# A six-stage decoder kernel: the last stage's weights and rows are loaded during the stage before it

## The chip, the core and the metric

The kernel runs on one core of a Trainium2 chip. One program computes a whole decoder pass. The metric is the device time of that program in microseconds (us); lower is better.

## The reference, cut to what matters

`x` is (8, 256, 256): 8 sequences of 256 rows of 256 floats. Six layers follow one another, each of the form `x = layernorm(x + layer(x))`: gated linear attention, cross attention over a context of 1601 rows, grouped experts, rotary attention, memory attention and a routed feed-forward layer. The change touches the last two.

```python
# memory attention: every sequence against its own context c (8, 1601, 256)
scores  = einsum('bsd,bmd->bsm', x, c) / sqrt(256)
scores  = where(mask[:, None, :], scores, -1e30)
readout = einsum('bsm,bmd->bsd', softmax(scores), c)
...
# routed feed-forward: E = 8 experts' places, K = 2 picks a row, CAP = 64 places each;
# all experts share the same weights, so the layer is computed for every row once
logits = x @ router_w.T ; probs = softmax(logits) ; top_p, top_i = top_k(probs, 2)
pos    = place of the row among those that picked the same expert; keep = pos < CAP
h      = gelu(x @ w1.T + b1, approximate=False) @ w2.T + b2       # 256 -> 1024 -> 256
out    = sum over the two picks of where(keep, h, 0) * top_p
```

## The kernel before

Each stage is a function that writes out one program for each engine; semaphores join them. At a stage's end all engines meet at a barrier, and the rows go through memory on the chip's HBM (`rows`) from one stage to the next. Products in f32 precision are made from f16 halves: a tensor is split into a "hi" part (the f16 rounding, on ScalarE) and a "lo" part (the rest, on VectorE or GpSimd), and each product is three f16 matmuls (hi·hi, hi·lo, lo·hi).

**The memory stage** (`memory_stage`, from L1739). SyncE loads for each sequence its rows, keys, mask and values, two sequences ahead. All engines follow one written-out order in slots `q`; a tile of 128 rows takes 4 slots (`SLOTS`), a sequence 8, so the last sequence has q = 56 to 63. In a slot TensorE transposes a chunk of probabilities (`turn`, L1930, which waits for the exponentials of its tile), makes scores for the tile after (`scores`, L1920) and multiplies a chunk two slots older with the values (`mix`, L1942). ScalarE makes the exponentials once a tile (`exp`, L1989), evicts each transposed chunk as hi (`probs_hi`, L1999), and in each slot also splits a chunk of the next sequence's keys or values (L1974, L1983); the last sequence has no next one. GpSimd makes their lo parts (L1847, L1857) and a few small operations a tile. SyncE stores each sequence as it is done (`store_x`, L121).

**Route** (`routed_stage`, from L2696). The rows come as 8 sequences of two tiles, then as 4 pairs of sequences (`PAIRS`). Before the change its order is:

- SyncE loads all at the stage's start, one issue after the other: sequence 0, the router's weights, sequences 1 to 7 (L2754), `b1`, `b2` (L2761, L2762), `w1` in two halves (L2764), `w2` (L2765).
- TensorE, for each sequence: `turn` (L2796), four 128x128 f32 transposes into one of four PSUM banks; and one sequence behind it `logits` (L2805), eight f32 matmuls of 8 columns. Before the first `logits` it waits for all three small loads (`small_loaded`, 16 * 3). After the last it waits for the whole of `xT_lo`, and goes on to the main loop.
- ScalarE, `turned`: it copies each transposed sequence as f32 for the logits (L2868, three buffers, so sequence i waits for `logits(i - 3)`), and as f16 hi (L2869). VectorE makes its lo (L2907). Then ScalarE makes w1's hi halves (L2873) and VectorE their lo halves (L2913), waits for all logits, shifts them (L2994 to L2996), ScalarE takes their exponentials (L2892), and VectorE picks two places a row (`picks`).
- The main loop counts q = 8p + f, with p the pair and f one of 8 chunks of 128 hidden units. `hidden(q)` (L2817) is six matmuls of 512 columns into one of three PSUM banks (`HBANKS`), so `hidden(q)` waits for the second Gelu of chunk q - 3. `gelu(q)` on ScalarE reads the bank twice: L2880 writes f32, L2884 writes f16 hi and frees the bank (`hT_hi`). Between chunk 1 and chunk 2 it makes w2's hi part (L2898). VectorE makes the hidden lo. From q = 8 on TensorE adds to each `hidden` a `down` (L2837), twelve matmuls of 256 columns of the pair before; `ranks` (L2825) stand at q = 8. Its last eight steps are `down` alone, and a last normalisation and store end the kernel.

Of the kernel before, what the change touches and what calls it, by code (L numbers as in the profile page):

```python
# [25 lines left out]
P = 128  # L26
# [1712 lines left out]
def memory_stage(k, x_in, x_out, ctxT_in, ctx_in, mask_in):  # L1739
# [51 lines left out]
    with nc.Block() as block:  # L1791
        @block.sync
        def _(sp):
# [23 lines left out]
            values(1)  # L1817
            for i in range(B):
                if i + 2 < B:
# [8 lines left out]
                    values(i + 2)  # L1828
                if i >= 1:
                    s.store_x(sp, i - 1)  # L1830
            s.store_x(sp, B - 1)
            sp.wait_ge(s.xo_stored, 16 * (B + 1))

        @block.gpsimd
        def _(pool):
# [39 lines left out]
            for q in range(FIRST, LAST):  # L1875
# [84 lines left out]
        def _(act):  # L1960
# [45 lines left out]
            for q in range(FIRST, LAST):  # L2006
# [689 lines left out]
def routed_stage(k, x_in, x_out, router, w1, b1, w2, b2):  # L2696
# [13 lines left out]
    rw, b1_s, b2_s = s.sb("rw", [P, DC, E]), s.sb("b1", [P, FC]), s.sb("b2", [P, D])  # L2710
    w1_in, w2_in = s.sb("w1_in", [P, DC, F]), s.sb("w2_in", [P, FC, D])
    w1_p = [s.sb(f"w1_{part}", [P, DC, F], F16) for part in ("hi", "lo")]
    w2_p = [s.sb(f"w2_{part}", [P, FC, D], F16) for part in ("hi", "lo")]
    x_all, z_all = s.sb("x_all", [P, NT, D]), s.sb("z_all", [P, NT, D])
# [17 lines left out]
    x_in_tiles = x_in.rearrange("(t p) d -> p t d", p=P)  # L2732
    out_tiles = x_out.rearrange("(t p) d -> p t d", p=P)
    x_here = [s.sem(f"x_here{i}") for i in range(B)]
    w1_loaded = [s.sem(f"w1_loaded{h}") for h in range(2)]
    (small_loaded, w2_loaded, const_ready, xT_f_ready, xT_hi, xT_lo, lg_ps, w1_hi, w1_ready, w2_hi, w2_ready,
     shifted, exps_ready, picked, rank_ps, ch, h_ps, h_ready, hT_hi, hT_lo, y_ps, weighed, base_ready, z_ready, bn_made,
     mv_made, ve_made, rstd_made, rows_ready, rows_stored) = (s.sem(n) for n in (
        "small_loaded", "w2_loaded", "const_ready", "xT_f_ready", "xT_hi", "xT_lo", "lg_ps", "w1_hi", "w1_ready",
# [8 lines left out]
    halves = [slice(h * HALF, (h + 1) * HALF) for h in range(2)]  # L2748

    with nc.Block() as block:  # L2750
        @block.sync
        def _(sp):
            def rows_in(i):
                sp.dma_start(x_all[:, i * ST:(i + 1) * ST, :], x_in_tiles[:, i * ST:(i + 1) * ST, :])\  # L2754
                  .then_inc(x_here[i], 16)

            rows_in(0)
            sp.dma_start(rw[:], router.rearrange("(c p) n -> p c n", p=P)).then_inc(small_loaded, 16)
            for i in range(1, B):
# [29 lines left out]
        def _(pe):  # L2789
# [52 lines left out]
            for i in range(B):  # L2842
                turn(i)
                if i == 1:
                    pe.wait_ge(small_loaded, 16 * 3)
                if i >= 1:
                    logits(i - 1)
            logits(B - 1)
            pe.wait_ge(const_ready, 1)
            pe.wait_ge(xT_lo, B)  # L2850
            for q in range(QS + FC):
                p, f = divmod(q, FC)
                if p < PAIRS:
                    hidden(p, f)
                if q == FC:
# [6 lines left out]
        def _(act):  # L2862
# [26 lines left out]
            weights_hi(0)  # L2889
# [223 lines left out]
```

## Time and profile before

| | |
|---|---|
| median of 3 runs | 3105.64 us (3103.76 to 3105.76) |
| the profiled execution | 3106.02 us, of which the span is 3104.2 us |
| busy share of the span | TensorE 92%, VectorE 71%, ScalarE 59%, GpSimd 62% |
| memory stage, first load issued to Route's first issue | 2771.35 to 2980.78 us of the span |
| Route, first issue to the end | 2980.78 to 3104.2 us |
| mean granted TensorE clock | 0.967 of full speed |

Times of the trace count from the start of the span. "Granted clock" is a share of 2.4 GHz; it takes only 1.00 (2.4 GHz) and 0.50 (1.2 GHz), and a value between them is a mean over a stretch in which it changed. In a timeline a bracket tells how long the engine had been idle and what ended it. A row that merges x8 instructions gives the time from the first one's start to the last one's end; matmuls overlap, so steps between starts are the better price of one.

### The profile page before, as it was taken

Reading aid. Unit: us, or ns where it says so; the run is one execution under the profiler, and the core shown is the slowest. Engines: PE = TensorE matmul, PEld = TensorE weight load, DVE = VectorE, ACT = ScalarE, POOL = GpSimd, SP = SyncE. Lnnn points to the kernel's source line nnn. Section 1 sums busy time; section 2 is a strip of 40 time slices with the busy share of each in tenths; the row PEclk is TensorE's granted clock in tenths of the full one; section 3 lists DMA queues with packets and bytes.
Section 4 is the critical chain, followed back from the end, with each engine's and each line's share of the span. In section 5 each row is a group of like instructions: output and inputs, shape, how many; then the busy total and the mean of one; then the engine's idle time right before and its main releaser. Section 6 shows DMA issues by size and latency. Waiting matters only on the chain. (4 is left out here: it accounts for less than half of the span.)

```text
span 3104.2 us, 64985 instructions
## 1 busy us (share of the span) xinstructions
PE 2841.3 (92%) x21844; PEld 2007.9 (65%) x21844; DVE 2199.3 (71%) x6549; ACT 1831.1 (59%) x4198; POOL 1920.8 (62%) x1834
## 2 busy tenths in 40 slices
PE   7889989989989989989999989958699999968979
PEld 6747757757757757757757757736366667745666
DVE  4567777767767767767767767735588888865646
ACT  6746646646646646646646646536377777755643
POOL 2358768768768768768768667604466666628711
PEclk8999999999999999999999999979899999989979
DMA  4017627627627627627627626531255444544420
GB/s 147 28 28 141 106 52 141 110 45 142 110 44 144 110 43 143 111 42 143 112 43 142 116 39 120 104 119 32 51 83 88 92 86 90 86 136 155 156 67 28
DMA packets 794888, 293.15 MB, mean 94 GB/s; under 512 B 720945, under 2 KB 768569, under 8 KB 794557
## 3 DMA queue, kind: packets, MB, share of 16 engines
q1 hardware_dynamic: 794558, 288.98, 46.6%
q8 instruction: 179, 2.93, 0.4%
q14 instruction: 151, 1.23, 0.1%
HBM read 100.13 MB, written 12.58 MB: 36 GB/s over the span
## 5 line engine op out<-in xcount | busy, mean ns | idle before, releaser
L1042 PE MATMUL ps<-cross_pT_sb,cross_v_sb 128*128 128x256 f16 (+1 forms) x4992 | 701.0, 273 | 4.6 <-DVE cross_pT_sb L1257 4.6
L1144 ACT ACTIVATE cross_sc_sb<-cross_sc_sb,cross_nmx_sb 128x1024 f32<-128x1024 f32 (+1 forms) x512 | 493.6, 964 | 201.3 <-DVE cross_nmx_sb L1282 199.1
L892 POOL TENSOR_TENSOR cross_stage_sb<-cross_sc_sb,cross_stage_sb 128x1024 f16<-128x1024 f32 x256 | 545.5, 2131 | 20.5
L1042 PEld LDWEIGHTS ps<-cross_pT_sb,cross_v_sb 128*128 128x128 f16 (+1 forms) x4992 | 471.5, 98 | 120.2 <-DVE cross_pT_sb L1257 5.9
L1277 DVE CUSTOM_DVE_ANT_0 cross_sc_sb<-ps,cross_mask_sb,cross_nm_sb 128x512 f32<-128x512 f32 (+1 forms) x768 | 451.8, 588 | 58.0 <-PE ps L1004 56.3
L890 POOL CAST cross_stage_sb<-cross_sc_sb 128x1024 f16<-128x1024 f32 x256 | 265.3, 1036 | 344.8 <-ACT cross_sc_sb L1144 344.1
L1257 DVE TENSOR_TENSOR cross_pT_sb<-ps,cross_pT_sb 128x512 f16<-128x512 f32 (+1 forms) x512 | 248.9, 486 | 159.3 <-ACT cross_pT_sb L1127 159.3
L1004 PE MATMUL ps<-cross_kT_lo_sb,cross_qT_hi_sb 128*128 128x512 f16 (+1 forms) x1024 | 342.6, 335 | 0.0
L1004 PE MATMUL ps<-cross_kT_hi_sb,cross_qT_hi_sb 128*128 128x512 f16 (+1 forms) x1024 | 340.7, 334 | 0.8 <-DVE cross_nm_sb L1277 0.8
L1004 PE MATMUL ps<-cross_kT_hi_sb,cross_qT_lo_sb 128*128 128x512 f16 (+1 forms) x1024 | 341.2, 333 | 0.0
L1127 ACT CAST cross_pT_sb<-ps 128x512 f16<-128x512 f32 (+1 forms) x512 | 212.2, 414 | 119.4 <-PE ps L1013 119.3
L2558 ACT ACTIVATE rotary_sc_sb<-rotary_sc_sb,rotary_nm_sb 128x128 f32<-128x128 f32 (+1 forms) x512 | 228.1, 449 | 41.7 <-DVE rotary_nm_sb L2625 40.1
L1013 PE MATMUL ps<-ident,cross_sc_sb 128*128 128x128 f32 (+1 forms) x1280 | 223.9, 273 | 11.7 <-DVE cross_v_sb L1249 10.2
L1013 PEld LDWEIGHTS ps<-ident,cross_sc_sb 128*128 128x128 f32 (+1 forms) x1280 | 159.8, 140 | 79.9 <-issue 21.7
L1277 DVE CUSTOM_DVE_ANT_0 cross_sc_sb<-ps,cross_mask_sb 128x512 f32<-128x512 f32 x256 | 176.9, 691 | 17.6 <-PE ps L1004 16.0
L2363 POOL TENSOR_TENSOR rotary_rot_sb<-rotary_byc_sb,rotary_bys_sb 128x512 f32<-128x512 f32 x80 | 101.7, 1271 | 132.5 <-DVE rotary_bys_sb L2615 132.5
L874 POOL TENSOR_TENSOR cross_rr_sb<-cross_rr_sb,neg_half 128x4 f32<-128x4 f32 x168 | 173.8, 1034 | 14.0
L2566 ACT ACTIVATE rotary_pT_hi_sb<-ps 128x384 f16<-128x384 f32 x256 | 123.0, 480 | 77.2 <-PE ps L2481 77.1
L2625 DVE CUSTOM_DVE_ANT_0 rotary_sc_sb<-ps,rotary_cm_sb 128x128 f32<-128x128 f32 (+1 forms) x512 | 160.0, 350 | 5.1 <-PE ps L2472 5.1
L2481 PE MATMUL ps<-ident,rotary_sc_sb 128*128 128x128 f32 x768 | 134.8, 285 | 29.8 <-ACT rotary_sc_sb L2558 26.1
L1004 PEld LDWEIGHTS ps<-cross_kT_hi_sb,cross_qT_lo_sb 128*128 128x128 f16 x1024 | 100.7, 98 | 91.6 <-issue 0.9
L2630 DVE SCALAR_TENSOR_TENSOR rotary_pT_lo_sb<-ps,rotary_pT_hi_sb 128x384 f16<-128x384 f32 x256 | 141.1, 551 | 19.8 <-ACT rotary_pT_hi_sb L2566 17.9
(426 smaller groups left out, 7375.6 us busy)
## 6 DMA issues: line engine op xcount, KB each, us to landing
cross_bq_sb<-x_bq SPq DMA_DIRECT2D x64, 256.0 KB, 3.9
memory_c_in_sb<-ctxT SPq DMA_DIRECT2D x8, 1601.0 KB, 7.0
cross_c_in_sb<-ctxT SPq DMA_DIRECT2D x24, 512.0 KB, 5.8
memory_v_in_sb<-ctx SPq DMA_DIRECT2D x8, 1536.0 KB
cross_mask_sb<-mask SPq DMA_DIRECT2D x45, 256.0 KB, 3.2
cross_pT_sb<-cross_stage_sb SPq DMA_TRANSPOSE x512, 3.2
cross_wq_in_sb<-x_wq SPq DMA_DIRECT2D x4, 512.0 KB, 8.8
cross_wo_in_sb<-x_wo SPq DMA_DIRECT2D x4, 512.0 KB, 9.9
```

Of the source, the lines that this page charges most:

```text
L874: pool.tensor_tensor(rr[0:m, x % 4, :], rr[0:m, x % 4, :], k.neg_half[0:m, 0:NKV], ALU.pow)\
L890: pool.tensor_copy(hi, p).then_inc(split_hi, 1)
L892: pool.tensor_tensor(lo, p, hi, ALU.subtract).then_inc(split_lo, 1)
L1004: last = pe.matmul(out[:, 0:w], qT[u % 2][q][:, (n % G) * P:(n % G + 1) * P], kT[kk][:, g, e0:e0 + w], start=q + kk == 0, stop=q == 1)
L1013: last = pe.transpose(t_bank(x)[0:rows[e], (e % G) * P:(e % G + 1) * P], sc[n % 3][:, e * P:e * P + rows[e]], ident[:])
L1042: last = pe.matmul(ps[:, OB[m % 2], 0:2 * P], v[vv][0:rows[e], e, g * HD:(g + 1) * HD], pT(m % 2, pp, e)[0:rows[e]].rearrange("p g s -> p ...
L1127: act.copy(pT_p[m % 2][0][0:r, G * j - DT:G * j - DT + ne, n % 2, :], t_bank(x)[0:r, 0:ne * P].rearrange("p (e s) -> p e s", e=ne)).then_i ...
L1144: act.activation(piece, piece, ACT.Exp, bias=nmx[:, n % 3:n % 3 + 1], scale=-1.0, accum_out=sums[:, n, part:part + 1]).then_inc(exp_done i ...
L1257: dve.tensor_tensor(lo, t_bank(x)[0:r, 0:ne * P].rearrange("p (e s) -> p e s", e=ne), hi, ALU.subtract)\
L1277: dve.tensor_tensor_reduce(sc[n % 3][:, e0:e0 + w], s_bank(x)[:, 0:w], mask[:, e0:e0 + w], -1.0, 3.0e38 if c == 0 else nm[:, n % 3, c - 1: ...
L2558: last = act.activation(part, part, ACT.Exp, bias=nm[:, m % 4, st:st + 1], scale=-1.0, accum_out=sums[:, n, st:st + 1])
L2625: dve.tensor_tensor_reduce(sc[m % 4][:, a:b], ps[:, SCB[m % 2], a:b], cm[:, a:b], -SCALE, 3.0e38, ALU.add, ALU.min, nm[:, m % 4, st:st + 1 ...
```

## The change

A new class `RouteEarly` holds Route's tiles for the rows (`x_all`), for w1, w2, `b1` and the router. The memory stage gets it as `later`:

- SyncE issues w1 (two halves), the router, `b1` and w2 after the first two sequences' loads and ahead of the loop (`later.loads`), 2.1 MB in all. In the loop it loads Route's rows of a sequence once the store of that sequence has landed (`later.rows_in`); Route itself loads only sequence 7, and `b2`.
- In the last sequence ScalarE scales and splits w1: behind `probs_hi` of slots q = 57 and q = 59 it gets two activations of 128x1024 each (`later.hi`), one that writes hi and one that scales the weights in place. GpSimd makes each lo with one subtraction of 128x1024 (`later.lo`) at q = 59 and q = 61.
- In Route TensorE no longer waits for the small loads. `logits` run four sequences behind the transposes, and those of sequences 4 to 7 stand behind `hidden(2)`. `hidden` of a pair waits for `xT_lo` of that pair alone. The split of w1 is gone from ScalarE and VectorE there.

```diff
@@ memory_stage
             values(1)
+            later.loads(sp)
             for i in range(B):
...
+                if i >= 2:
+                    sp.wait_ge(s.xo_stored, 16 * i)
+                    later.rows_in(sp, i - 2)
                 if i >= 1:
                     s.store_x(sp, i - 1)
+            sp.wait_ge(s.xo_stored, 16 * B)
+            later.rows_in(sp, B - 2)
             s.store_x(sp, B - 1)
+            later.all_loaded(sp)
...
+                if i == B - 1 and r in (3, 5):
+                    later.lo(pool, (r - 3) // 2)
...
+                    elif n == NH - ST and j in (1, 3):
+                        later.hi(act, j // 2)
@@ RouteEarly (new)
+    def hi(self, act, h):
+        f = self.halves[h]
+        act.wait_ge(self.w1_loaded[h], 16)
+        act.activation(self.w1_p[0][:, :, f], self.w1_in[:, :, f], ACT.Copy, scale=self.WSCALE)
+        act.activation(self.w1_in[:, :, f], self.w1_in[:, :, f], ACT.Copy, scale=self.WSCALE).then_inc(self.hi_made, 1)
+    def lo(self, pool, h):
+        f = self.halves[h]
+        pool.wait_ge(self.hi_made, h + 1)
+        pool.tensor_tensor(self.w1_p[1][:, :, f], self.w1_in[:, :, f], self.w1_p[0][:, :, f], ALU.subtract)\
+            .then_inc(self.lo_made, 1)
@@ routed_stage
-            rows_in(0)
...
-            for i in range(1, B):
-                rows_in(i)
...
+            early.rows_in(sp, B - 1)
             sp.dma_start(b2_s[:], b2.partition_broadcast(P)).then_inc(small_loaded, 16)
...
             def hidden(p, f):
-                if p == 0 and f % (FC // 2) == 0:
-                    pe.wait_ge(w1_ready, f // (FC // 2) + 1)
+                if f == 0:
+                    pe.wait_ge(xT_lo, 2 * (p + 1))
...
             for i in range(B):
                 turn(i)
-                if i == 1:
-                    pe.wait_ge(small_loaded, 16 * 3)
-                if i >= 1:
-                    logits(i - 1)
-            logits(B - 1)
+                if i >= 4:
+                    logits(i - 4)
             pe.wait_ge(const_ready, 1)
-            pe.wait_ge(xT_lo, B)
             for q in range(QS + FC):
                 p, f = divmod(q, FC)
                 if p < PAIRS:
                     hidden(p, f)
+                if q == HBANKS - 1:
+                    for i in range(B - 4, B):
+                        logits(i)
...
-            weights_hi(0)
-            weights_hi(1)
...
-            weights_lo(0)
...
-            weights_lo(1)
```

## Rows read from the trace of the kernel before

**Rows 1.** The chain of work that ended last: start us, us, what, in Route.

```profile
2985.79 5.64 DMA route_b_sb<-m_b
...
2998.25 0.95 PE ps L2796 x4
...
2999.20 1.51 PE ps L2805 x8
...
3024.98 0.43 PE ps L2825 x2
```

**Rows 2.** Windows: us, then each engine's busy time, TensorE's granted clock, DMA share, GB/s.

```profile
2991.40:3006.40 15.00, 14.93 (x73) 14.93 (x74) 3.46 (x5) 5.37 (x10) 0.00 (x0) 0.50 0.31 111
...
3019.60:3085.80 66.20, 66.17 (x444) 43.77 (x445) 43.10 (x98) 34.72 (x57) 5.72 (x5) 1.00 0.05 17
```

**Rows 3.** The timeline of SyncE: start us, duration, instruction.

```profile
2980.78 0.36 SPq L2754 DMA_DIRECT2D route_x_all_sb<-rows  x1
```

**Rows 4.** The timeline of TensorE where Route's first-layer products begin.

```profile
3010.10 0.58 PE L2817 MATMUL ps<-route_xT_hi_sb,route_w_hi_sb 128*128 128x512 f16 x1 [0.33 <-DVE route_w_lo_sb L2913]
...
3015.13 0.38 PE L2817 MATMUL ps<-route_xT_hi_sb,route_w_hi_sb 128*128 128x512 f16 x1
...
3018.80 0.38 PE L2817 MATMUL ps<-route_xT_hi_sb,route_w_lo_sb 128*128 128x512 f16 x1
```

**Rows 5.** The timelines of VectorE and ScalarE in Route.

```profile
3009.88 0.28 DVE L2994 COPY route_lgs_sb<-ps 128x128 f32<-128x128 f32 x1
...
3007.55 2.02 ACT L2873 ACTIVATE route_w_hi_sb<-route_w_in_sb 128x1024 f16<-128x1024 f32 x2
...
3010.84 0.31 ACT L2892 ACTIVATE route_lgs_sb<-route_lgs_sb 128x128 f32<-128x128 f32 x1 [1.27 <-DVE route_lgs_sb L2996]
...
3014.20 0.69 ACT L2880 ACTIVATE route_h_sb<-ps,route_b_sb 128x512 f32<-128x512 f32 x1
...
3018.86 0.71 ACT L2884 ACTIVATE route_hT_hi_sb<-ps,route_b_sb 128x512 f16<-128x512 f32 x1
```

**Rows 6.** The timeline of ScalarE in the memory stage's last sequence.

```profile
2960.22 0.60 ACT L1999 ACTIVATE memory_pT_hi_sb<-ps 128x512 f16<-128x512 f32 x1 [1.82 <-PE ps L1930]
...
2964.22 0.60 ACT L1999 ACTIVATE memory_pT_hi_sb<-ps 128x512 f16<-128x512 f32 x1 [0.36 <-PE ps L1930]
...
2964.82 1.63 ACT L1989 ACTIVATE memory_sc_sb<-memory_sc_sb,memory_nm_sb 128x1601 f32<-128x1601 f32 x1
```

**Rows 7.** The timeline of TensorE after three waits, two in memory, one in rotary.

```profile
2966.74 0.60 PE L1930 MATMUL ps<-ident,memory_sc_sb 128*128 128x128 f32 x4
...
2932.60 0.63 PE L1930 MATMUL ps<-ident,memory_sc_sb 128*128 128x128 f32 x4 [2.00 <-DVE memory_pT_lo_sb L2056]
...
2933.38 0.64 PE L1920 MATMUL ps<-memory_c_lo_sb,memory_xT_hi_sb 128*128 128x512 f16 x1
...
2465.86 0.55 PE L2481 MATMUL ps<-ident,rotary_sc_sb 128*128 128x128 f32 x3 [1.35 <-ACT rotary_sc_sb L2558]
```

**Rows 8.** The costliest groups, one of GpSimd: busy us, mean ns, idle before.

```profile
L892 POOL TENSOR_TENSOR cross_stage_sb<-cross_sc_sb,cross_stage_sb 128x1024 f16<-128x1024 f32 x256 | 545.5, 2131 | 20.5
```

**Rows 9.** The timelines of ScalarE and TensorE in the experts stage.

```profile
2153.82 1.28 ACT L1570 ACT_TABLE_LOAD   x1
...
2155.11 0.87 ACT L1570 ACTIVATE experts_g_sb<-ps 128x384 f32<-128x384 f32 x2
...
2117.58 0.97 PE L1464 MATMUL ps<-experts_gw_sb,experts_xT_sb 128*128 128x32 f32 x8
...
2118.39 0.33 PE L1477 MATMUL ps<-experts_gu_hi_sb,experts_xT_hi_sb 128*128 128x384 f16 x1
```

**Rows 10.** Windows at the head of the memory stage.

```profile
2797.00:2799.00 2.00, 0.31 (x3) 0.07 (x1) 0.98 (x4) 2.00 (x5) 2.00 (x3) 1.00 0.99 404
...
2801.00:2803.00 2.00, 2.00 (x9) 1.07 (x8) 0.70 (x2) 0.73 (x2) 2.00 (x3) 0.50 0.00 0
```

**Rows 11.** The timeline of ScalarE where sequence 2's keys are first split.

```profile
2814.19 1.04 ACT L1974 CAST memory_c_hi_sb<-memory_c_in_sb 128x1024 f16<-128x1024 f32 x1
```

More of the change, by code:

```diff
@@ L1736, in experts_stage, with memory_stage @@
     early.staging.close()
-def memory_stage(k, x_in, x_out, ctxT_in, ctx_in, mask_in):
+def memory_stage(k, x_in, x_out, later, ctxT_in, ctx_in, mask_in):
     nc, ps, ident = k.nc, k.ps, k.ident
@@ L2693, in rotary_stage, with __init__, sb, sem @@
     early.ctx.close()
-def routed_stage(k, x_in, x_out, router, w1, b1, w2, b2):
+class RouteEarly:
+    WSCALE = 64.0
+    def __init__(self, k, x_in, router, w1, b1, w2, b2):
+        self.k, self.ctx, self.staging, self.sems = k, ExitStack(), ExitStack(), []
+        F, NT = w1.shape[1], B * ST
+        self.a, self.rows = dict(router=router, w1=w1, b1=b1, w2=w2), x_in.rearrange("(t p) d -> p t d", p=P)
+        self.halves = [slice(h * F // 2, (h + 1) * F // 2) for h in range(2)]
+        self.x_all = self.sb("x_all", [P, NT, D])
+        self.w2_in = self.sb("w2_in", [P, F // P, D])
+        self.w1_p = [self.sb(f"w1_{part}", [P, DC, F], F16) for part in ("hi", "lo")]
+        self.rw, self.b1 = self.sb("rw", [P, DC, router.shape[1]]), self.sb("b1", [P, F // P])
+        self.w1_in = self.sb("w1_in", [P, DC, F], at=self.staging)
+        self.x_here = [self.sem(f"x_here{i}") for i in range(B)]
+        self.w1_loaded = [self.sem(f"w1_loaded{h}") for h in range(2)]
+        self.small_loaded, self.hi_made, self.lo_made = (self.sem(n) for n in ("small_loaded", "hi_made", "lo_made"))
+    def sb(self, name, shape, dt=F32, at=None):
+        return (at or self.ctx).enter_context(self.k.nc.sbuf_tensor(f"route_{name}_sb", shape, dt, side="right"))
+    def sem(self, name):
+        self.sems.append(self.k.nc.alloc_semaphore(name=f"route_early_{name}"))
+        return self.sems[-1]
+    def loads(self, sp):
+        w1 = self.a["w1"].rearrange("(c p) n -> p c n", p=P)
+        for h, f in enumerate(self.halves):
+            sp.dma_start(self.w1_in[:, :, f], w1[:, :, f]).then_inc(self.w1_loaded[h], 16)
+        sp.dma_start(self.rw[:], self.a["router"].rearrange("(c p) n -> p c n", p=P)).then_inc(self.small_loaded, 16)
+        sp.dma_start(self.b1[:], self.a["b1"]).then_inc(self.small_loaded, 16)
+        sp.dma_start(self.w2_in[:], self.a["w2"].rearrange("(c p) n -> p c n", p=P)).then_inc(self.small_loaded, 16)
+    def rows_in(self, sp, i):
+        sp.dma_start(self.x_all[:, i * ST:(i + 1) * ST, :], self.rows[:, i * ST:(i + 1) * ST, :]).then_inc(self.x_here[i], 16)
+    def all_loaded(self, sp):
+        sp.wait_ge(self.small_loaded, 16 * 3)
+    def hi(self, act, h):
[8 more added lines that the diff above has]
+            .then_inc(self.lo_made, 1)
@@ L2709, in routed_stage @@
     s = Stage(k, "route", x_in, x_out)
[L2710 to L2712 removed]
+    rw, b1_s, w2_in, w1_p, x_all, x_here = early.rw, early.b1, early.w2_in, early.w1_p, early.x_all, early.x_here
+    b2_s = s.sb("b2", [P, D])
+    s.sems += early.sems
     w2_p = [s.sb(f"w2_{part}", [P, FC, D], F16) for part in ("hi", "lo")]
[L2714 removed]
+    z_all = s.sb("z_all", [P, NT, D])
     xT_f = [s.sb(f"xT{n}", [P, DC, S]) for n in range(3)]
@@ L3096, in build @@
                 early = RotaryEarly(k, *[ap[name] for name in STAGES[3][1]])
-            stage(k, rows, after, *([early] if n < 4 else []), *[ap[name] for name in names])
+            if n == 4:
+                early = RouteEarly(k, after, *[ap[name] for name in STAGES[5][1]])
+            stage(k, rows, after, early, *[ap[name] for name in names])
+            if n == 4:
+                early.staging.close()
             rows = after
+        early.ctx.close()
 def kernel(**inputs):
```

28 lines of the change are left out of this document (4 added, 24 removed).

## The prediction, made before the changed kernel ran

> **What bounds the kernel now.** I read the chain of waits first, since it names what Route waits for. Its issues take SyncE from 2980.78 us on, and TensorE, idle but for two transposes, then waits for `b1`, which lands 5.64 us after its issue, at 2991.43 [rows 1, 3]. From there TensorE is the chain: a `turn` costs 0.95 and a `logits` 1.51 us [rows 1]. The windows say at which clock: 0.50 granted, 1.2 GHz, over 15.00 us in which TensorE is busy 14.93 us; and in the main loop 1.00, with 66.17 of 66.20 us busy [rows 2]. So the main loop has no idle time to give, and this change can only move its start. The first product `hidden(0)` starts at 3010.10 and ranks, the mark of the steady loop, at 3024.98 [rows 4, 1]. Whatever time `ranks` moves, the end moves.
>
> **The sum, in Route.** Let T be the first `turn`, which now has its rows at once: T is just after Route's first issue, 2980.85 [rows 3], plus what the memory stage loses (below).
>
> - Eight turns and four logits ahead of `hidden(0)`: 8 x 0.95 + 4 x 1.51 = 13.6 us. ScalarE's two reads of a bank are about 1 us, `turn(4)` and later wait for a lo part made 3 us before, and ScalarE's wait for `logits(i - 3)` holds no transposition: no added stall. Before, T to `hidden(0)` was 29.2 us.
> - `hidden(0)` to `hidden(2)`, 18 products. They step 0.42 us at 1.2 GHz (12 in 5.03 us) and 0.216 at 2.4 (17 in 3.67) [rows 4]; the clock rose about 4.6 us after the first. So 10.9 products in 4.6 us and 7.1 x 0.216 = 1.5: 6.1 us.
> - `logits` of 4 to 7. The experts' eight small f32 matmuls at the high clock step from 2117.58 to 2118.39, 0.81 us [rows 9]; four times, 3.2 us. At the low clock it is 4 x 1.51 = 6.0.
> - VectorE's shift and its handover: last product at 3009.77 by rows of the chain, VectorE 3009.88, exponentials 3010.84, so 1.1 us; exponentials 0.31 [rows 5].
> - The table for Gelu. Before it loaded behind `hidden(0)`; now it comes straight after the exponentials. In the experts stage a load starts at 2153.82 and the next activation at 2155.11, 1.3 us [rows 9]. Then two Gelus, 1.2 us.
>
> T to the first `hT_hi`: 13.6 + 6.1 + 3.2 + 1.4 + 1.3 + 1.2 = 26.8 us. TensorE has by then waited 3.9 us (1.4 + 1.3 + 1.2) for it, and so restarts at 1.2 GHz: waits of 2.00 us in the memory stage are followed by 0.64 us products [rows 7].
>
> The Trainium skill, "ScalarE: Activation LUTs", section "What ACT_TABLE_LOAD costs", adds a drain to the load and comes to about 2.66 us. The trace's step of 1.3 us disagrees; by the page's figure the time would be an estimated 1.4 us longer.
>
> **What the memory stage loses.** w1's split cost ScalarE 2.02 us for two activations of 128x1024 in Route [rows 5]; the change needs four, in two lumps of 1.9 to 2.0. The first lump, behind q = 57, finds a hole: ScalarE was idle 1.82 us before 2960.22 [rows 6]; it is free. The second, behind q = 59, finds 0.36 us before the eviction of 2964.22 and then exponentials at 2964.82, the last tile's, with no idle time between [rows 6]. So those come 1.9 - 0.4 = 1.5 us late, perhaps 1.3. Queued behind them on TensorE is `turn` of q = 60, which waits for these exponentials and which started at 2966.74 without an idle moment [rows 7]; all mixes stand behind it. I take 1.3 us of stall, and every later step of the stage, its store and the barrier inherit it. Bounds: 0 if evictions run ahead; 1.5, and 1.9 more if the stall also lowers the clock for some 3.8 us. Waits of 1.35 us in the rotary stage left the clock up, 2.00 us did not [rows 7]; I take no fall. GpSimd's two subtractions, of some 2.1 us each by the cross stage's of that shape [rows 8], lie in its idle time of the last sequence; VectorE's small `ve` may wait a microsecond behind the second, where the evictions are late anyway: nothing.
>
> **The moved transfers.** The five issues enter SyncE's queue ahead of load, keys, mask and values of sequence 2, in a stretch in which the DMA engines are full: share 0.99 at 404 GB/s, and empty from 2801 on [rows 10]. 2.1 MB at 350 to 404 GB/s is 5 to 6 us, so sequence 2's keys and mask land by some 2807; they are first needed at 2814.19 [rows 11]. Hidden by 7 us of slack; its values were issued only after that idle stretch. The row loads (256 KB each) stand ahead of a store which SyncE waits for anyway; sequence 6's is issued before the last store is ready. The last rows' load has 11 us until `turn(7)`. Nothing.
>
> **From T to `ranks`.** T = 2980.85 + 1.3 = 2982.15. First `hT_hi` at 3008.95; before it was 3015.46, two half-microsecond evictions after 3014.20 [rows 5]: 6.5 us gained there. `hidden(3)` and `hidden(4)` start with it: 10.9 products at the low clock, the rest at the high, done at 3013.8. ScalarE meanwhile has the second Gelu pair and w2's split, as before, so `hT_hi` 3 is at 3013.1; pairs of 1.15 us follow: 4 at 3014.25, 5 at 3015.3 (after `hidden(4)`), 6 at 3016.45. TensorE: `hidden(5)` 3013.8 to 3015.1, (6) to 3016.4, (7) to 3017.7, (8), which needs `hT_hi` 6, to 3019.0. Before, 3024.8. The gain is 5.8, less rounding 5.7 us. All behind (picks, w2's lo, hidden lo) comes earlier by as much or is not waited for.
>
> The profiled execution of 3106.02 is 1.8 us above its span; 3106.0 - 5.7 = 3100.3. It stands 0.4 us above the median, so the median goes from 3105.64 to 3099.9 us. A difference of 0.2% (6.2 us) is about the least that a measurement of this kernel can tell from none, so this forecast lies at that edge.
>
> **Rivals.**
>
> 1. *The forecast*: 0.50, own range 3098.5 to 3101.3.
> 2. *More is kept*: ScalarE's lump costs TensorE nothing (+1.3), or the clock holds over the 3.9 us wait (then `hidden(8)` is bound by ScalarE's pairs, ending at 3018.3, +0.7), or rises sooner in `hidden(0)` (+0.5). 3097.4 to 3099.2. For it: TensorE may lag a little at q = 60. Against: the rows show no lag. 0.22.
> 3. *Losses add up to about 3 us in the clock*: the memory stage's stall lowers the clock (-1.9), or it falls again under `logits` 4 to 7, whose like ran for 15 us at 0.50 (-2.8 at most), or the table switch takes longer. 3101.3 to 3104. 0.20.
> 4. *The turns warm the clock*: five transpositions in a row, 4.7 us, which this trace never had cold. Logits and turns behind them at half price would give 4 us more: 3096. Against it: turns and logits back to back never raised it in 15 us [rows 2]. 0.04. The Trainium skill, "TensorE: Matmul & The Clock Gate", section "Part 4: PE-mode transpose", says transposes do not count as activity; by that rule this rival is out, and the window of 15 us at 0.50 agrees.
> 5. *Slower*: the weights' transfers, in front of sequence 2's in a full queue, delay its keys beyond their slack. They would have to land 7 us later than I reckon before anything waits, and 6 more before the gain is gone, 12 for a loss over 0.2%: 3112. That is as if the 2.1 MB moved at about 110 GB/s; the rows show 404. 0.04.
>
> **How the numbers follow.** Faster by over 0.2% means under 3099.4: 0.18 of the first, all but a little of the second (0.21), the fourth: 0.43. Slower: 0.03 of the fifth. The rest, 0.54, is within 0.2%. The range, 3097.0 to 3103.2, holds the first case, most of the second and two thirds of the third.
>
> **What the profile after would show.** Route's first `turn` at 2982.1, no wait for DMA before it; its granted clock 0.50 up to some 4.6 us into `hidden(0)`; TensorE idle 3.9 us ahead of `hidden(3)` and slow products behind; the exponentials of the last memory tile at 2966.2 and a wait of 1.3 us on TensorE before `turn` of q = 60; sequence 2's keys split at 2814 as before; `ranks` at 3019.2. I am wrong if the head of the memory stage moves, if the last tile's exponentials do not, or if the clock in the first 20 us of Route differs.

## The result and the profile after

The changed kernel takes 3097.4 us, median of 9 runs (3094.07 to 3102.83), against 3105.64 us of the kernel before (9 runs, 3103.76 to 3110.49) on the same chip: a ratio of 0.9972, 95% interval 0.9962 to 0.9981, so 0.28% faster. The forecast of 3099.9 us was 2.5 us too high. The time lies inside the stated range, but the gain is 8.2 us where 5.7 were forecast, and what the prediction held likeliest, a gain of at most 0.2%, is not what was measured: 0.28%, with an interval from 0.19 to 0.38%.

The profiled execution took 3094.53 us, with a span of 3092.8 against 3104.2: 11.4 us less. Four differences add up to it. The memory stage begins 0.14 us earlier (first load at 2771.21, before 2771.35). From there to Route's first issue it takes 211.06 us, before 209.43: 1.63 lost. From that issue to `ranks` it takes 31.15 us, before 44.04: 12.89 gained. `ranks` to the end is 79.38 us in both. (Here and below `ranks` is the start in TensorE's timeline; the chain, as in [rows 1], puts it 0.16 us later.) TensorE's timeline before:

```profile
3024.82 0.59 PE L2825 MATMUL ps<-route_pick_sb,route_upto_sb 128*128 128x256 f32 x2
```

**The memory stage** did nearly what the prediction says. ScalarE's timeline in the last sequence, against [rows 6] (start us, duration, engine, line, instruction; in brackets idle time before it and what ended it):

```profile
2960.28 0.60 ACT L2008 ACTIVATE memory_pT_hi_sb<-ps 128x512 f16<-128x512 f32 x1
...
2963.81 1.05 ACT L2749 ACTIVATE route_w_hi_sb<-route_w_in_sb 128x1024 f16<-128x1024 f32 x1
2964.76 1.05 ACT L2750 ACTIVATE route_w_in_sb<-route_w_in_sb 128x1024 f32<-128x1024 f32 x1
2965.71 0.59 ACT L2008 ACTIVATE memory_pT_hi_sb<-ps 128x512 f16<-128x512 f32 x1
2966.18 1.63 ACT L1998 ACTIVATE memory_sc_sb<-memory_sc_sb,memory_nm_sb 128x1601 f32<-128x1601 f32 x1
```

The first pair fits in the hole: the eviction behind it starts at 2960.28, before at 2960.22. The second pushes the exponentials from 2964.82 to 2966.18. TensorE's `turn` of q = 60, which had no idle moment before it in [rows 7], now waits:

```profile
2967.96 0.66 PE L1939 MATMUL ps<-ident,memory_sc_sb 128*128 128x128 f32 x4 [0.99 <-ACT memory_sc_sb L1998]
```

Its transposes step at the high clock, so the wait of 0.99 us did not lower it. GpSimd's lo part costs what [rows 8] said, and SyncE's and ScalarE's rows show that the transfers were hidden: sequence 2's keys are issued at 2795.92, and their split starts at 2814.22, against 2814.19 in [rows 11].

```profile
2965.89 2.13 POOL L2755 TENSOR_TENSOR route_w_lo_sb<-route_w_in_sb,route_w_hi_sb 128x1024 f16<-128x1024 f32 x1 [3.33 <-ACT route_w_in_sb L2750]
```

```profile
2795.92 1.20 SPq L1798 DMA_DIRECT2D memory_c_in_sb<-ctxT  x1
...
2982.27 0.36 SPq L2741 DMA_DIRECT2D route_x_all_sb<-rows  x1
```

```profile
2814.22 1.04 ACT L1983 CAST memory_c_hi_sb<-memory_c_in_sb 128x1024 f16<-128x1024 f32 x1
```

**Route** did not. The chain of waits has no DMA in it now (against [rows 1]), and its first logits are short:

```profile
2982.32 4.50 PE ps L2844 x20
2986.81 1.23 PE ps L2853 x8
...
2991.89 3.90 PE ps L2865 x18
2995.79 3.48 PE ps L2853 x32
...
3003.29 10.29 PE ps L2865 x36
```

`logits` were 1.51 us before; 1.23 is one during which the clock rises. The windows, which answer to [rows 2] (us; busy time and count of TensorE, its weight loads, VectorE, ScalarE, GpSimd; then granted clock, DMA share, GB/s):

```profile
2982.30:2987.00 4.70, 4.68 (x23) 4.70 (x23) 1.88 (x3) 3.03 (x6) 1.02 (x6) 0.50 0.34 84
2987.00:2991.70 4.70, 4.70 (x43) 4.70 (x43) 1.58 (x3) 3.14 (x6) 0.00 (x0) 0.94 0.01 3
...
2995.60:2999.30 3.70, 3.67 (x33) 3.55 (x32) 0.77 (x2) 1.07 (x2) 0.00 (x0) 1.00 0.00 0
2999.30:3003.30 4.00, 0.01 (x1) 0.02 (x2) 3.21 (x12) 2.92 (x5) 0.00 (x0) 0.75 0.00 0
3003.30:3008.00 4.70, 4.70 (x12) 1.63 (x13) 3.98 (x9) 4.70 (x7) 0.00 (x0) 0.50 0.00 0
3008.00:3013.40 5.40, 5.40 (x26) 2.55 (x25) 4.81 (x8) 5.31 (x9) 0.00 (x0) 0.99 0.01 3
```

The clock is 0.50 at first and 1.00 from about 2987.6, 5.3 us after the first `turn` at T = 2982.32: the second window holds 0.6 us at 0.50 and 4.1 at 1.00. The prediction had it at 0.50 until some way into `hidden(0)`. TensorE's timeline (the rows that answer to [rows 4]) shows what comes of it:

```profile
2991.75 0.38 PE L2865 MATMUL ps<-route_xT_hi_sb,route_w_hi_sb 128*128 128x512 f16 x1
...
2995.63 3.63 PE L2853 MATMUL ps<-route_rw_sb,route_xT_sb 128*128 128x8 f32 x32
3003.29 0.61 PE L2865 MATMUL ps<-route_xT_hi_sb,route_w_hi_sb 128*128 128x512 f16 x1 [4.02 <-ACT route_hT_hi_sb L2927]
...
3013.42 0.59 PE L2873 MATMUL ps<-route_pick_sb,route_upto_sb 128*128 128x256 f32 x2
```

`hidden(0)` starts 9.4 us after T (forecast 13.6), and all its products are 0.38 us rows, 18 in 3.9 us (forecast 6.1). The wait before `hidden(3)` is 4.02 us (forecast 3.9), the first products behind it are slow again (12 in the window from 3003.30), and `ranks` stand at T + 31.1 (forecast T + 36.9). ScalarE's rows, against [rows 5], show that this chain was right:

```profile
3000.35 0.31 ACT L2933 ACTIVATE route_lgs_sb<-route_lgs_sb 128x128 f32<-128x128 f32 x1 [2.60 <-DVE route_lgs_sb L3028]
3000.67 1.28 ACT L2923 ACT_TABLE_LOAD   x1
3001.97 0.69 ACT L2923 ACTIVATE route_h_sb<-ps,route_b_sb 128x512 f32<-128x512 f32 x1
3002.55 0.68 ACT L2927 ACTIVATE route_hT_hi_sb<-ps,route_b_sb 128x512 f16<-128x512 f32 x1
```

From exponentials to first Gelu is 1.62 us: the load takes its 1.28 and the Gelu follows 0.02 later. The Trainium skill, "ScalarE: Activation LUTs", section "What ACT_TABLE_LOAD costs", adds a drain and gives 2.66 us for a switch; the measurement decides, and it is 1.3.

### The profile page after: what moved, and what is told of

The parts are those of the page before. It is cut to its first block and busy times, and to the rows that moved or that the text cites. A ratio compares the mean times of both kernels' runs of the same rounds, so it can differ in the third digit from the quotient of the medians.

```text
span 3092.8 us, 64991 instructions
## 1 busy us (share of the span) xinstructions
PE 2833.1 (92%) x21844; PEld 2002.0 (65%) x21844; DVE 2197.3 (71%) x6547; ACT 1833.1 (59%) x4200; POOL 1925.5 (62%) x1836
## 3 DMA queue, kind: packets, MB, share of 16 engines
q14 instruction: 150, 1.23, 0.1%
## 5 line engine op out<-in xcount | busy, mean ns | idle before, releaser
L1013 PE MATMUL ps<-ident,cross_sc_sb 128*128 128x128 f32 (+1 forms) x1280 | 223.8, 273 | 11.8 <-DVE cross_v_sb L1249 10.3
L2641 DVE SCALAR_TENSOR_TENSOR rotary_pT_lo_sb<-ps,rotary_pT_hi_sb 128x384 f16<-128x384 f32 x256 | 141.0, 551 | 19.8 <-ACT rotary_pT_hi_sb L2577 17.9
```

Source lines behind the costliest of these rows:

```text
L1013: last = pe.transpose(t_bank(x)[0:rows[e], (e % G) * P:(e % G + 1) * P], sc[n % 3][:, e * P:e * P + rows[e]], ident[:])
```

## The experiments

The other runs ask whether that early clock is a rule, what sets it, and what the rest of the change cost. Times below are counted from T, the first `turn`; they are read from each kernel's TensorE and ScalarE timelines and windows of 2 us and less, from which the moment of the clock's rise is worked out (a window at 0.86 has 0.72 of its time at 1.00). "Clock fell" is how long before T it last fell to 0.50; the first `hT_hi` counts to its end.

| kernel | order of logits | clock fell | first rises | `hidden(0)` | first `hT_hi` | `ranks` | median us (n) |
|---|---|---|---|---|---|---|---|
| before | i - 1 | 3.3 | 34.2 | 29.2 | 34.6 | 44.0 | 3105.64 (9) |
| changed | i - 4, four behind `hidden(2)` | 4.9 | 5.3 | 9.4 | 20.9 | 31.1 | 3097.4 (9) |
| same, second time | same | 4.9 | 5.3 | 9.4 | 20.9 | 31.1 | 3100.1 (10) |
| same, third time | same | 4.8 | 19.1 | 13.2 | 28.5 | 38.4 | 3097.3 (9) |
| `e_lag_one_behind` | i - 1, four behind `hidden(2)` | 4.8 | 15.6 | 13.4 | 26.0 | 35.4 | 3097.89 (8) |
| `e_lag_one` | i - 1, all ahead | 4.8 | 22.6 | 19.9 | 24.0 | 33.5 | 3096.37 (6) |
| `e_no_defer` | i - 4, all ahead | 4.4 | 22.9 | 20.1 | 24.2 | 33.7 | 3096.27 (10) |
| `e_spread` | as changed | 4.1 | 2.8 | 8.2 | 19.7 | 29.2 | 3092.12 (6) |
| `e_ahead_spread` | i - 4, all ahead | 3.9 | 3.0 | 13.8 | 17.9 | 27.4 | 3088.16 (4) |
| `e_best` | i - 4, all ahead | 3.9 | 3.0 | 13.8 | 17.9 | 26.8 | 3088.88 (4) |
| `e_best_again` | same | 3.4 | 3.4 | 13.8 | 17.9 | 27.1 | 3090.08 (6) |
| `e_warm` | as changed | no | up at T | 10.0 | 25.3 | 35.0 | 3096.89 (9) |
| `e_best_warm` | as `e_best` | no | up at T | 12.8 | 16.9 | 26.3 | 3090.75 (4) |

(For "before" T is 2980.85, just after its first issue, as in the prediction. In `e_warm` and `e_best_warm` the clock is up at T; it falls 5.3 and 9.6 us after it.)

**The changed kernel twice more, nothing edited.**

> The changed kernel once more, for a second profile of the same program. Theory 1 (the run of five turns without a pause lets the clock rise before the first logits): the granted clock rises again some 4 to 5 us after Route's first turn, and the time is 3094 to 3098 us. Theory 2 (the first profile was a lucky execution, and in most the clock rises only under hidden(0) to hidden(2), as I forecast): the clock stays at 0.50 until 3 to 5 us into hidden(0), and the execution takes about 3100 us.

3100.1 us (3092.12 to 3105.55), ratio 0.9981 [0.9969, 0.9993]. The profiled execution, the fastest of the ten, repeats the first trace to 0.1 us, as theory 1 says. But the median is over its 3094 to 3098, and the ten executions spread over 13 us, the kernel before's over 4, three at 3110 apart.

> The changed kernel once more, nothing edited. Theory A (the granted clock under the first five turns and the logits behind them is not the same in every execution; all else is the same): the executions fall in two groups again, some at 3092 to 3095 us with a mean clock of 0.970 or more, the others at 3097 to 3103 with 0.968 to 0.970, median 3097 to 3100. If the profiled execution is of the second group, its trace shows the clock at 0.50 from the first turn into hidden(0), hidden(0) 13.6 us after the first turn and ranks 36.9 after it; if of the first, hidden(0) at 9.4 and ranks at 31.1. Theory B (the two traces so far are the rule and the spread lies elsewhere): a profiled execution of 3099 us or more with ranks at 31 us after the first turn.

3097.3 us (3087.73 to 3100.61), ratio 0.9971 [0.9961, 0.9981]. Its profiled execution took 3100.61 us, with the other clock. TensorE's timeline, with T at 2981.12:

```profile
2981.12 4.50 PE L2844 MATMUL ps<-ident,route_x_all_sb 128*128 128x128 f32 x20 [6.83 <-PEq L104]
...
2994.34 0.59 PE L2865 MATMUL ps<-route_xT_hi_sb,route_w_hi_sb 128*128 128x512 f16 x1
...
3001.10 4.55 PE L2853 MATMUL ps<-route_rw_sb,route_xT_sb 128*128 128x8 f32 x32
3009.68 0.61 PE L2865 MATMUL ps<-route_xT_hi_sb,route_w_hi_sb 128*128 128x512 f16 x1 [4.03 <-ACT route_hT_hi_sb L2927]
...
3019.50 0.59 PE L2873 MATMUL ps<-route_pick_sb,route_upto_sb 128*128 128x256 f32 x2
```

and two of its windows (us; TensorE busy; clock, DMA share, GB/s), then, within logits 4 to 7, two with all engines:

```profile
2981.10:2994.30 13.20, 13.18 (x64) 0.50 0.11 31
2998.10:3000.10 2.00, 2.00 (x6) 0.50 0.00 0
```

```profile
3002.60:3003.60 1.00, 1.00 (x12) 1.00 (x11) 0.35 (x1) 0.62 (x2) 0.00 (x0) 1.00 0.00 0
3003.60:3004.60 1.00, 1.00 (x7) 1.00 (x7) 0.42 (x2) 0.00 (x0) 0.00 (x0) 0.50 0.00 0
```

Same program, same 20 transposes in 4.50 us, no wait: the clock stays at 0.50 for 19 us. Here the prediction's sum holds: `hidden(0)` at 13.2 (forecast 13.6), `ranks` at 38.4 (36.9). The 1.5 us over are two sizes: the rise comes 5.9 us into `hidden(0)`, not 4.6, so the 18 products take 6.8 us, not 6.1; and the clock falls again under logits 4 to 7 with TensorE busy throughout, so these take 4.55 us, not 3.2. That was rival 3's mechanism, and it came with the forecast's case. That this execution's 3100.61 us agrees with the forecast of 3100.3 for the profiled one is partly luck, as its memory stage began 1.2 us sooner than that of the kernel before. Theory A stands in its main point: the clock differs between executions of one program. Of all 28 executions of the changed kernel the median is 3097.5 us; the twelve with a mean clock of 0.970 or more have a median of 3094.9, the other sixteen one of 3100.4. They are not two clean groups: they lie from 3087.73 to 3105.55 us, and part of that comes from ahead of Route, as the memory stage began between 2768.90 and 2771.21 us in these three profiles. The two traces with `ranks` at 31.1 are of 3092.12 and 3094.53 us, the one with 38.4 of 3100.61.

**The order of turns and logits.** Three kernels change only that.

```diff
@@ e_lag_one_behind
-                if i >= 4:
-                    logits(i - 4)
+                if 1 <= i <= 4:
+                    logits(i - 1)
@@ e_no_defer (e_lag_one: logits(i - 1) in the loop and the last behind it)
+            for i in range(B - 4, B):
+                logits(i)
             pe.wait_ge(const_ready, 1)
...
-                if q == HBANKS - 1:
-                    for i in range(B - 4, B):
-                        logits(i)
```

> The changed kernel with the first four logits each one sequence behind its turn in place of four, so that no five turns stand in a row; logits 4 to 7 stay behind hidden(2). The work is the same. Theory A (only a run of turns at the head is ever followed by the high clock ahead of hidden(0)): no execution under 3096; the clock stays at 0.50 until 4 to 5 us into hidden(0), which comes 13.6 us after the first turn, ranks 36 to 37 after it; median 3099.5 to 3101, which is what the prediction's sum describes. Theory B (the order of turns and logits has nothing to do with it): two groups as in the changed kernel, some executions at 3092 to 3095.

> The changed kernel with the order of logits as before the change: logits(i - 1) behind turn(i), and all eight ahead of hidden(0). Everything loaded and split early stays. Theory 1: turns interleaved with logits from the start keep the clock at 0.50 as they did before the change, so turns and logits take 8 x 0.95 + 8 x 1.51 = 19.7 us, hidden(0) starts 19.7 us after the first turn (about 3002) and rises to the high clock 4.6 us in; first hT_hi about 3002 + 5.3, ranks about 3014 to 3016: 1 to 3 us slower than the changed kernel's 3097.4. Theory 3 (it is only the absence of waits, not the kind of work, that lets the clock rise): it rises 4 to 5 us after the first turn here too, hidden(0) starts 12 us after the first turn, and the time is some 3 to 5 us below the changed kernel's.

> The changed kernel with logits of sequences 4 to 7 ahead of hidden(0) instead of behind hidden(2), the lag of four kept. Theory 1: the clock is up for logits 1 to 7, hidden(0) starts about 12.9 us after the first turn (2995.2), the exponentials, the table load and the first Gelu run beside hidden(0) to hidden(2), TensorE waits almost nothing for the first hT_hi (2999.3) and the clock doesn't fall; w2's split on ScalarE then costs a wait of 1.5 us, and ranks come about 5 us earlier than in the changed kernel: 3092 to 3093 us. Rival (the deferred logits cost nothing, ScalarE's chain is bound elsewhere): within 1 us of 3097.4.

`e_lag_one_behind`: 3097.89 us (3096.75 to 3099.46), ratio 0.9976 [0.9965, 0.9986]. Its eight executions lie within 2.7 us and none is under 3096, where nine of 28 of the changed kernel are. The clock stays at 0.50 for 15.6 us. That agrees with theory A, but its median is 1.6 us under the least that theory A gave, since the rise came 2.2 us into `hidden(0)` and the clock then held under logits 4 to 7 (the last window below): both of the losses of the third trace are missing. By theory B, with the changed kernel's nine in 28, eight executions without one under 3096 would be unusual, but not out of reach.

```profile
2980.50:2993.90 13.40, 13.40 (x64) 13.15 (x65) 3.78 (x6) 6.71 (x13) 1.00 (x6) 0.50 0.13 31
2993.90:2996.10 2.20, 2.20 (x8) 0.79 (x6) 1.06 (x2) 0.62 (x2) 0.00 (x0) 0.50 0.00 0
...
2998.90:3002.50 3.60, 3.60 (x33) 3.54 (x31) 0.77 (x2) 1.07 (x2) 0.00 (x0) 1.00 0.00 0
```

`e_lag_one`: 3096.37 us (3094.61 to 3102.29), ratio 0.9972 [0.9959, 0.9984]. `e_no_defer`: 3096.27 us (3094.34 to 3100.73), ratio 0.9974 [0.9964, 0.9983]. Both profiles have the clock at 0.50 for over 22 us, `e_no_defer` despite its five turns in a row, so these don't always raise it. Both expectations missed: `e_lag_one` is not 1 to 3 us slower than the changed kernel, and `e_no_defer` is not at 3092 to 3093. None of its ten executions is under 3094.3, where one with an early rise would take an estimated 3089 to 3091 (`e_ahead_spread`'s 3088.16 below, 1.05 us for the memory stage, and up to 1.9 for a rise at 5.3 instead of 2.8, the difference between 31.1 and 29.2 in the table). And both have `ranks` at 33.5 to 33.7 where the changed kernel at the same low clock has 38.4: at that clock, putting logits 4 to 7 behind `hidden(2)` loses, by 4.7 us here and by 1.9 in the pair with the first logits one behind (35.4 against 33.5), where the clock didn't fall under them. In the medians, which mix both clocks, it is only some 1.2 us, less than the executions spread. With all logits ahead, the table load and the first Gelu run beside `hidden(0)` to `hidden(2)`, and the wait before `hidden(3)` shrinks from 4.03 to 0.43 us:

```profile
3009.91 0.39 PE L2865 MATMUL ps<-route_xT_hi_sb,route_w_hi_sb 128*128 128x512 f16 x1 [0.43 <-ACT route_hT_hi_sb L2926]
```

Its products are fast from the start. The deferral buys logits at the high clock and pays for them with a wait that lowers it. Where the clock rises early it loses as well, 1.8 us: `ranks` at 29.2 in `e_spread`, against 27.4 in `e_ahead_spread`, which differs from it by the deferral alone.

**The clock held up by unused work.**

```diff
@@ e_warm, memory_stage, behind TensorE's last mix
+            pe.wait_ge(sc_read, NC * NH)
+            for n in range(28):
+                pe.matmul(ps[:, 0, :], xT_p[1][0][:, 0, 0:P], c_p[1][0][:, 0, 0:BANK], start=True, stop=True)
```

> The changed kernel with 28 added products of 512 columns on TensorE behind the memory stage's last mix, into a bank nobody reads (they compute nothing that is used), so that it is busy until just before the barrier. If the executions of the changed kernel differ by whether the clock is up under Route's turns and logits (mine: 3092 to 3096 where it is, about 3100 where it isn't), then here it is up from the first turn in every execution: turns step 0.45 us but ScalarE's two reads of 1 us bound them, hidden(0) starts 8 to 9 us after the first turn instead of 9.4 or 13.6, and all executions lie between 3089 and 3095, with no group at 3098 to 3106. Rival (the spread comes from another part of the kernel, and the added products only delay the barrier): the spread stays, and the time is equal or longer.

3096.89 us (3090.96 to 3101.04), ratio 0.997 [0.996, 0.998]: no gain over the changed kernel, and a spread of 10 us. So the expectation, all executions between 3089 and 3095, missed. The clock is 1.00 at T and falls 5.3 us later, under turns and logits (windows from the last `mix`, and from T = 2981.56):

```profile
2974.20:2980.40 6.20, 6.20 (x30) 2.66 (x28) 2.39 (x8) 0.00 (x0) 0.70 (x1) 1.00 0.14 46
2981.60:2985.60 4.00, 3.33 (x30) 3.12 (x31) 1.70 (x3) 3.03 (x6) 0.96 (x6) 1.00 0.44 98
2985.60:2987.60 2.00, 2.00 (x17) 2.00 (x17) 1.07 (x2) 1.71 (x4) 0.00 (x0) 0.80 0.00 0
2987.60:2991.00 3.40, 3.40 (x19) 3.40 (x18) 1.23 (x2) 1.51 (x3) 0.00 (x0) 0.50 0.00 0
```

TensorE was not busy throughout: it idled 1.12 us ahead of T and, in the second window, 0.67 us before `turn(4)`. So this run alone doesn't show that `turn` and `logits` fail to hold the high clock. The falls in the third trace and in the kernels at the end of this section do, as TensorE had no idle time from T to them.

**ScalarE's lump in the memory stage.** One of w1's four activations behind each of q = 56 to 59, in place of two behind 57 and 59.

```diff
@@ e_spread
-                    elif n == NH - ST and j in (1, 3):
-                        later.hi(act, j // 2)
+                    elif n == NH - ST:
+                        later.hi_part(act, j // 2, j % 2)
```

> The changed kernel with the four activations that scale and split w1 in one slot each (q = 56 to 59) instead of two pairs. My step on the memory stage (the second pair makes the last tile's exponentials 1.3 us late, and TensorE's turn of q = 60 waits 1 to 1.3 us for them): that wait shrinks to 0.0 to 0.4 us and Route starts 0.9 us earlier; the time is 0.5 to 1.3 us below the changed kernel's. Rival (ScalarE's lateness is not what moves Route's start): no change in Route's first issue, 2982.3.

3092.12 us (3089.66 to 3099.28), ratio 0.996 [0.9948, 0.9973]. The wait at q = 60 is gone, and the memory stage's first load to T takes 210.06 us, against 211.11 in the changed kernel: the stall cost 1.05 us there, where the prediction had 1.3. TensorE's `turn` of q = 60, and ScalarE's timeline:

```profile
2965.36 0.66 PE L1939 MATMUL ps<-ident,memory_sc_sb 128*128 128x128 f32 x4
...
2962.16 1.05 ACT L2758 ACTIVATE route_w_in_sb<-route_w_in_sb 128x1024 f32<-128x1024 f32 x1
2963.11 0.59 ACT L2008 ACTIVATE memory_pT_hi_sb<-ps 128x512 f16<-128x512 f32 x1
2963.58 1.63 ACT L1998 ACTIVATE memory_sc_sb<-memory_sc_sb,memory_nm_sb 128x1601 f32<-128x1601 f32 x1
```

The median gained some 5 us on the changed kernel's 3097.5, more than that. In its profile the clock rose 2.8 us after T, within the first five turns (windows from T = 2979.72 on), and `ranks` came at 29.2:

```profile
2981.20:2982.20 1.00, 1.00 (x7) 1.00 (x6) 0.25 (x1) 1.00 (x3) 0.00 (x0) 0.50 0.85 292
2982.20:2983.20 1.00, 1.00 (x10) 1.00 (x9) 0.71 (x2) 1.00 (x3) 0.00 (x0) 0.86 0.14 44
```

Why the clock was kinder there is not shown, and six executions are few for it. But the edit does two things: it also brings T some 1 us nearer to the clock's last fall. The table has it 3.4 to 4.1 us before T in all four kernels with this edit, with the rise 2.8 to 3.4 us after T; in the four other traces that begin with the same five turns it is 4.4 to 4.9 us, with two rises at 5.3 us and two only after 19 us.

**Only the small loads earlier.** The kernel before, with `b1` and `b2` issued straight after the router's weights and ahead of sequences 1 to 7.

```diff
@@ e_small_first, SyncE in Route, against the kernel before
             sp.dma_start(rw[:], ...)
-            for i in range(1, B):
-                rows_in(i)
             sp.dma_start(b1_s[:], ...)
             sp.dma_start(b2_s[:], ...)
+            for i in range(1, B):
+                rows_in(i)
```

> The kernel before the change with one edit in Route's loads: b1 and b2 are issued right behind the router, ahead of the rows of sequences 1 to 7. It tells how much of the change was only TensorE's 5.0 us wait for the small loads. My sum: the logits start 5 us earlier, turns and logits need 8 x 2.46 us from there and w1 is loaded and split by then, so the time is 3100 to 3102 us. Rival (the rows of the sequences then come late and TensorE waits for each): 3103 to 3106.

3101.65 us (3100.29 to 3103.26), ratio 0.9987 [0.9978, 0.9997]. The wait in the chain for `b1` had hidden another, for sequence 1's rows, and 2.98 us of the 5.00 remain:

```profile
2986.32 1.12 PE L2796 MATMUL ps<-ident,route_x_all_sb 128*128 128x128 f32 x4 [2.98 <-DMA route_x_all_sb<-rows]
```

About 3.4 us of the change's 8 are to be had by this order alone (the kernel before took 3105.08 us beside it), as the expectation had it.

**The edits together.** `e_ahead_spread` is `e_no_defer` and `e_spread` in one. `e_best` also makes w2's hi part before the exponentials; `e_best_warm` adds the unused products.

```diff
@@ e_best, ScalarE in Route, besides the edits of e_no_defer and e_spread
+            act.activation(w2_p[0][:], w2_in[:], ACT.Copy, scale=WSCALE).then_inc(w2_hi, 1)   # ahead of the wait for `shifted`
...
-                if q == 1:
-                    act.activation(w2_p[0][:], w2_in[:], ACT.Copy, scale=WSCALE).then_inc(w2_hi, 1)
```

> The changed kernel with three edits: all logits ahead of hidden(0), w1's four activations in one slot each, and w2's hi split ahead of the wait for the shifted logits on ScalarE. Expected: memory stage 0.9 us shorter as in the run of that edit alone; with the clock at 0.50 under turns and logits, ranks come 33.7 (the run with logits ahead of hidden(0)) less 0 to 1.8 (w2's split off the Gelu chain) after the first turn: 3093 to 3095 us; with the clock up there, 25 to 27 us after it: 3086 to 3089. Rival (w2's split was hidden in the chain): no gain over the run with logits ahead alone but for the 0.9 us.

> The kernel with three edits once more (logits 4 to 7 ahead of hidden(0), w1's four activations one for each tile, w2's hi split ahead of the wait for the shifted logits), nothing new. Expected 3088.5 to 3091, 0.45 to 0.55% faster than before; if the first measurement was a lucky draw of the clock under the turns: 3092 to 3094.

> Logits 4 to 7 ahead of hidden(0), as in the run that did that alone, and the four activations of w1's hi part one for each of the last four tiles, as in the run that did that alone; w2's hi split stays where the change has it, between the Gelus. If the two gains add: 3096.3 and 3092.1 against 3098.9 of the changed kernel give 3089.5 to 3094. If w2's place is what made the kernel with all three edits fast (it held ScalarE's chain 1.8 us), this one is 1.5 to 2.5 us slower than that: 3090.5 to 3092. If w2's place does nothing: 3089.

> The kernel of the three edits with the 28 unused products added behind the memory stage's last mix. Clock up from the first turn on, no wait long enough to lose it: ranks 24 to 26 us after the first turn, 3085 to 3088 us in every execution. Rival (the clock falls under the eight-column logits whatever went ahead): 3091 to 3095.

`e_best`: 3088.88 us (3088.54 to 3093.12), ratio 0.9948 [0.9932, 0.9965]. The same again: 3090.08 us (3085.39 to 3097.02), ratio 0.9947 [0.9933, 0.9961]. `e_ahead_spread`: 3088.16 us (3084.77 to 3088.3), ratio 0.9939 [0.9924, 0.9953]. `e_best_warm`: 3090.75 us (3088.83 to 3094.91), ratio 0.9958 [0.9941, 0.9974]. So the three kernels without unused products are some 0.5 to 0.6% under the kernel before and 7 to 9 us under the changed one. That is at least the sum of the two gains: 1.2 and 5.4 us off 3097.5 would be 3090.9, and `e_ahead_spread` is 0.8 us under the least that was expected of it. The sum has little meaning, since the four executions here may all have the early clock, and the ten of `e_no_defer` seem to have the late one. A time by itself doesn't tell which: the profiled executions of `e_best` and `e_best_again`, with `ranks` at 26.8 and 27.1, took 3093.12 and 3093.38 us, because their memory stage began at 2775.17 and 2775.48. `e_best_warm` missed its 3085 to 3088 us: the clock was up at T and fell 9.6 us later. Neither w2's place nor the unused products are seen in the time: `ranks` at 27.4 without the early split, 26.8 and 27.1 with it, so my belief that w2 held up ScalarE's chain by 1.5 to 2.5 us fell. TensorE's timeline of `e_ahead_spread` (T = 2979.75) and, behind it, its windows in logits 3 to 7:

```profile
2979.75 3.81 PE L2853 MATMUL ps<-ident,route_x_all_sb 128*128 128x128 f32 x20 [6.83 <-PEq L104]
...
2987.26 6.47 PE L2862 MATMUL ps<-route_rw_sb,route_xT_sb 128*128 128x8 f32 x40
```

```profile
2986.80:2989.10 2.30, 2.30 (x24) 2.30 (x23) 1.38 (x2) 1.88 (x5) 0.00 (x0) 1.00 0.00 0
2989.10:2990.00 0.90, 0.90 (x9) 0.90 (x8) 0.59 (x1) 0.90 (x3) 0.00 (x0) 0.74 0.00 0
2990.00:2993.00 3.00, 3.00 (x16) 3.00 (x15) 0.87 (x3) 0.36 (x1) 0.00 (x0) 0.50 0.00 0
```

The clock rises, and falls at 2989.5 under the logits. The two traces of `e_best` show the same, with the fall at 9.8 and 10.3 us.

## Why the prediction was wrong

The step that failed is the first of the sum: "Eight turns and four logits ahead of `hidden(0)`: 8 x 0.95 + 4 x 1.51 = 13.6 us". It prices every turn and logits at 1.2 GHz. In two of three traces of the changed kernel the clock rose 5.3 us after T, the twelve operations took 9.4 us, `hidden(0)` to `hidden(2)` took 3.9 us instead of 6.1, and `ranks` came 5.8 us earlier than forecast, at T + 31.1 instead of T + 36.9. In the third it stayed low, and the step and the sum held to 0.4 and 1.5 us. The time is a mixture: 31.1 and 38.4 us from T to `ranks` are 7.3 us apart, and the median over all executions falls between. That it lies within 2.5 us of the forecast says little for the sum, which describes only one of the two.

The case was written down, as rival 4, and given 0.04, and the prediction named the sign of it, another clock in the first 20 us of Route. I based that on 15 us of turns and logits at 0.50 in [rows 2], and carried it to an order that those rows do not have: five turns in a row after an idle TensorE. The profiles since then speak for that order only in part. Of eight traces with five turns in a row and no unused work ahead, six show the rise under them or the logits behind, two (the third trace, `e_no_defer`) do not; of the four with turns and logits in turn (before, `e_small_first`, `e_lag_one`, `e_lag_one_behind`), none does. But four of the six also have `e_spread`'s edit, and without it two of four rise. A rival that fits as well, and that no run separates from the order, is the moment: how long before T the clock last fell, which in the table sorts, among the eight, the four early rises (4.1 us and less) from the other four (4.4 and more). A run with `e_spread`'s edit and the logits one behind the turns would tell. What decides between the changed kernel's two cases stays open.

The Trainium skill, "TensorE: Matmul & The Clock Gate", "Part 4: PE-mode transpose", says that the full clock does not engage for transposes, which would have excluded all of this. The rise in `e_spread`, 2.8 us into a stretch of nothing but f32 transposes, disagrees, and the measurement decides; I should have let the difference in order weigh more.

The other steps:

- *Turns wait for nothing*: right. No wait from T to the last logits in any trace of the changed kernel.
- *Logits 4 to 7, 3.2 us*: 3.63 us at the high clock, and 4.55 where it fell under them. These count to the last one's end; so counted, [rows 9] give 3 x 0.81 + 0.97 = 3.4.
- *VectorE's shift, exponentials, table, two Gelus*: right (1.1, 0.31, 1.30, 1.26), and so is the wait, 4.02 us against 3.9, with the fall of the clock behind it.
- *The gain behind the wait*: first `hT_hi` to `ranks` 10.2 and 9.9 us, forecast 10.1. Right.
- *The memory stage*: exponentials 1.36 us late as forecast (1.3 to 1.5), TensorE's wait 0.99 instead of 1.3; with `e_spread` it is 1.05 us in the stage's length. The stage lost 1.6 us in all; 1.4 are there at its last `mix`, and 0.2 come behind it.
- *Transfers hidden, first pair free, GpSimd free*: right, as the rows of after show.
- *The clock 4.6 us into `hidden(0)`*: in the trace of before it rose at 3015.1, which is 5.0 us into it, so the reading was 0.4 short; and it rose 2.2 to 5.9 us into it in the other traces that reach `hidden(0)` at the low clock. One reading had been taken for a constant.

The order's own cost was in the sum, but not its alternative: that the same 3.9 us wait makes the deferral a loss showed only when `e_no_defer` was set beside a trace at the same clock.

## What to carry to other kernels

Where a stretch runs at the low clock, an edit that changes the order of its operations, not only their start, puts the clock itself in question: price the stretch at both levels and give each its chance, and profile the same kernel several times, as one trace shows one draw. Work that is moved off a cold start to run at the higher clock must not stand ahead of a chain on another engine that TensorE then waits for. Preparing the next stage in the holes of this one is nearly free if it comes in pieces no longer than the holes: with `e_spread` the memory stage is 0.6 us longer than before the change, with the two lumps 1.6.

## What the runs showed of the hardware

- f32 transposes of 128x128 were followed by the high clock after 2.8 to 5.3 us in six traces (in the two at 5.3 with 1 us of logits behind the transposes), and not in 19 us and more in two of nearly the same stream.
- Transposes and eight-column f32 matmuls, back to back with TensorE busy 100%, let the clock fall from 1.00 to 0.50: 9.8 us after T in `e_ahead_spread`, 2.5 us into logits 4 to 7 in the third trace. In `e_warm`, with a wait of 0.67 us on the way, it fell 5.3 us after T. It stayed up over the 3.6 us of logits 4 to 7 in two traces of the changed kernel.
- Stages ahead of the memory stage, which are the same in all kernels, end at different times: its first load stood between 2768.90 and 2775.48 us in 14 profiles, eleven of them under 2771.6. So spans of single profiles aren't to be compared without this mark, and executions without a profile don't carry it; its cause stays open.
